# A six-layer local-attention kernel on eight cores: norms and deviations by logarithm and exponential, maxima subtracted by VectorE, a new order

## Chip, cores, metric

One Trainium2 chip (trn2), all eight cores, one batch element of 256 tokens on each; the cores don't talk to each other. The metric is device time in microseconds of the slowest core: 362.06 us before, the median of two runs (361.19 and 362.93).

## What is computed

A full attention block with layer norm, then six layers of local attention and a gated feed-forward part, then a last layer norm. All is fp32. Per layer, cut to what matters:

```python
def attn_layer(x, Wqkv, qs, ksc, Wo):
    q, k, v = split(x @ Wqkv)                  # 16 heads of 64
    q = l2norm(q) * qs                         # t / max(|t|, 1e-12), per head
    k = l2norm(k) * ksc
    q = q * cos * scale + rotate_half(q) * sin * scale
    k = k * cos / scale + rotate_half(k) * sin / scale
    return local_attention(q, k, v) @ Wo       # windows of 32, a look of 64 keys, softmax

def ffn_layer(x, g, bln, W1, b1, W2, b2):
    xn = (x - mean) / sqrt(var + 1e-5) * g + bln
    a, gate = split(xn @ W1 + b1)
    return a * gelu(gate) @ W2 + b2

for i in range(6):
    x = attn_layer(shift_tokens(x), ...) + x
    x = ffn_layer(shift_tokens(x), ...) + x
```

## The kernel before

The 256 tokens of a core are two tiles, t = 0 and t = 1, of 128 tokens on the 128 partitions. The 16 heads are worked in two halves h of 8 heads, so that one PSUM bank (128x512) holds a half of q (j = 0, 2), of k (j = 1, 3), of v, of the scores or of the context. Tile 1 looks back at the last 32 keys of tile 0; otherwise the tiles depend on each other only through the shift of tokens by one.

**A layer of one tile.** TensorE projects q and k (L483) into psA and psB and v (L491) into psC. ScalarE squares each half (L668) and stores V (L662); VectorE multiplies by the cosine and sine tables (L839, L841) and sums the squares by head (L847). GpSimd adds cosine and sine parts (L379) and scales by the inverse norm (L384). TensorE turns the result, four 128x128 transposes per half (L500); ScalarE stores it as qT or kT (L677, L684, L685). Mask (L510) and scores (L522, 16 small matmuls listed as 32) go into psA or psB; VectorE takes the maxima (L873), TensorE adds their negative to the scores by two bf16 matmuls (L532), ScalarE takes the exponential (L699). The weights are summed (L888), turned, stored and applied to V (`weigh`, L547); VectorE normalises the context (L900), TensorE turns it and applies Wo (L563). Then come residual (L906), the centring matmul (L464), the squared deviation (L653), the normalised x (L811), its transpose (L468), gain (L911), up (L572), GELU (L712), product (L918), down (L578) and the next x (L924).

**Inverse norm and deviation before.** VectorE computes 1/sqrt by an integer guess and iteration: ten small instructions of 128x16 for each half of a tile (`norm_step`, L856 to L868, the guess at L788), eight of 128x1 for each layer norm of a tile (`dev_step`, L796 to L804). The maxima are split into two bf16 parts (L878, L883) for the shift matmuls.

**V and its layout.** ScalarE stores a tile's V in two halves. When both are there, SyncE copies V from SBUF to SBUF into `Vw`, where each block of 32 queries finds its 64 keys: 6 DMAs for tile 0, 10 for tile 1 (`lay_out_v`, L340 to L344). `weigh` waits until all of a tile's copies have landed (`v_in`). SyncE issues them in its program's order, with the loads of the next weights (L323, L326) between.

**Order.** Each engine runs a fixed program. For every step there is a tuple of beats, one number per tile and half; `over_beats` walks through 216 beats per layer with tile 1 lagging by 63, and on each engine emits the steps whose beat has come. So the tables set the order in which an engine takes its steps, not a time: between engines only semaphores count. ScalarE loads another function table (L694) where GELU follows an exponential in its order or the other way round.

Of the kernel before, what the change touches and what calls it, by code (L numbers as in the profile page):

```python
# [15 lines left out]
BF16 = mybir.dt.bfloat16  # L16
# [21 lines left out]
RSQRT_BITS = 0x5F3759DF  # L38
NEWTON = 3
CUBIC = 2  # L40
NORM_OPS = 2 + 4 * CUBIC
NORM_MULTIPLE = (8 / 3) ** CUBIC
DEV_OPS = 2 + 2 * NEWTON
UNHALVED = [1.0]
for _ in range(NEWTON):
    UNHALVED.append(-2.0 * UNHALVED[-1] ** 3)
# [20 lines left out]
SCALED = (0, 1, 2, 3), (0, 1, 2, 3)  # L67

PROJECT_QK = (0, 2, 17, 36), (0, 12, 26, 36)
PROJECT_V = (13, 27), (6, 54)  # L70
TURN_QK = (57, 64, 87, 93), (75, 85, 105, 113)
MASK = (59, 95), (49, 118)
SCORE = (82, 107), (96, 124)
SHIFT = (106, 125), (109, 135)
TURN_P = (116, 135), (116, 141)
PV = (128, 144), (130, 151)
TURN_C = (142, 156), (145, 158)
WO_AT = (151, 165), (159, 163)
CENTRE = 174, 169
TURN_XN = 197, 194  # L80
UP = (201, 205), (199, 203)
DOWN = 211, 207

SQUARE = (3, 9, 25, 43), (3, 21, 31, 52)
STORE_V = (19, 80), (23, 63)
STORE_QK = (60, 71, 90, 96), (80, 90, 110, 117)
EXP = (111, 131), (112, 139)
STORE_P = (120, 139), (122, 147)
STORE_C = (145, 161), (150, 161)
SQUARE_DEV = 177, 171  # L90
GELU = 207, 204

ROTATE = (7, 15, 48, 62), (20, 29, 42, 78)
SUM_SQUARES = (4, 11, 40, 55), (16, 25, 46, 67)
NORM_STEPS = ((21, 24, 28, 30, 32, 34, 38, 44, 45, 47), (61, 65, 68, 70, 72, 73, 74, 76, 77, 78)), ((37, 39, 41, 45, 50, 55, 58, 60, 64, 66), (71, 77, 86, 91, 92, 94, 95, 97, 99, 100))
MAX = (97, 114), (103, 131)
HIGH = (101, 119), (106, 132)
LOW = (103, 122), (107, 133)
SUM_WEIGHTS = (124, 146), (115, 140)
RECIP = (133, 150), (137, 149)  # L100
NORM_CTX = (137, 152), (143, 154)
RESID = 171, 167
# [63 lines left out]
def postln_kernel(nc, d, out):  # L166
    ctx = ExitStack()
    with ctx:
# [68 lines left out]
        context, cT = P, PT  # L237

# [126 lines left out]
        def _(pool):  # L365

            for buffer in (XS[:, :, 0:1], XR[:, :, 0:1], kT[0][:], kT[1][:], Vw[0][:], Vw[1][:]):
                last = nc.gpsimd.memset(buffer, 0.0)
# [7 lines left out]
            def add(l, t, j):  # L376
                pool.wait_ge(sin_done[t], 4 * l + j + 1)
                pool.wait_ge(cos_done[t], 4 * l + j + 1)
                nc.gpsimd.tensor_tensor(qs[t][j], qs[t][j], qc[t][j % 2], ALU.add).then_inc(added[t], 1)  # L379

# [6 lines left out]
            def beat(l, t, s):  # L387
                if s in ADD[t]:
                    add(l, t, ADD[t].index(s))
                if s in SCALE_QK[t]:  # L390
                    scale_qk(l, t, SCALE_QK[t].index(s))

# [3 lines left out]
        def _(pe):  # L396
# [88 lines left out]
            def project_v(l, t, h):  # L485
                for k in range(t + 1):
                    pe.wait_ge(xs_ready[k], l + 1)
                if h == 1:
                    pe.wait_ge(v_stored[t], 2 * l + 1)
                at = 2 * INNER + h * HALF  # L490
                nc.tensor.matmul(psC[t][:, :], XS[:, l, tokens(t)], wqkv[:, l % 2, at:at + HALF], start=True, stop=True).then_inc(projv_done[t], 1)  # L491

            def turn(l, t, name, source):

                bank, done, stored, n = turn_at(l, t, name)
                need(pe, stored, n)
                if name in TURNED_IN_C:
                    pe.wait_ge(v_stored[t], 2 * l + 2)
# [4 lines left out]
            def turn_qk(l, t, j):  # L503
                pe.wait_ge(rotated[t], 4 * l + SCALED[t].index(j) + 1)
                turn(l, t, "qk"[j % 2] + str(j // 2), qs[t][j])
# [6 lines left out]
            def score(l, t, h):  # L512

                for k in range(t + 1):
                    for name in "qk":
                        _, _, stored, n = turn_at(l, k, f"{name}{h}")
                        pe.wait_ge(stored, n + 1)
                bank = psAB[t][h]
                for c in range(HALF_PAIRS):
                    for i in range(BLOCKS):  # L520
                        key = WINDOW * max(i - 1 + t, 0)
                        mm = nc.tensor.matmul(looks(bank[WINDOW * i:WINDOW * i + WINDOW, 128 * c:128 * c + 128]), qT[t][:, HALF_PAIRS * h + c, WINDOW * i:WINDOW * i + WINDOW],  # L522
                                              kT[t][:, HALF_PAIRS * h + c, :, key:key + LOOK], start=False, stop=False, skip_group_check=True)
# [12 lines left out]
            def turn_p(l, t, h):  # L536
                pe.wait_ge(exped[t], 2 * l + h + 1)
                turn(l, t, f"P{h}", P[t][:, HALF * h:HALF * h + HALF])

            def weigh(l, t, h):  # L540

                _, _, stored, n = turn_at(l, t, f"P{h}")
                pe.wait_ge(stored, n + 1)
                pe.wait_ge(v_in[t], 16 * V_LOADS[t] * (l + 1))
# [6 lines left out]
            def turn_c(l, t, h):  # L551
                pe.wait_ge(ctx_ready[t], 2 * l + h + 1)
                turn(l, t, f"C{h}", context[t][:, HALF * h:HALF * h + HALF])

            def project_out(l, t, h):
                _, _, stored, n = turn_at(l, t, f"C{h}")
                pe.wait_ge(stored, n + 1)
                if h == 0:
                    pe.wait_ge(v_stored[t], 2 * l + 2)
                    pe.wait_ge(turn_c_stored[t], len(TURNED_IN_C) * (l + 1))  # L560
                    pe.wait_ge(rest_in[l % 2], 16 * (l // 2 + 1))
# [19 lines left out]
            def beat(l, t, s):  # L581
# [10 lines left out]
                if s in SHIFT[t]:  # L592
# [429 lines left out]
```

## Time and profile before

| | us |
|---|---|
| median of the runs shown (two) | 362.06 |
| the profiled execution, its own time | 361.79 |
| its span on the slowest core (core 0) | 359.7 |
| spans of the eight cores | 355.8 to 359.7 |
| busy: TensorE, VectorE, ScalarE, GpSimd | 297.8, 291.5, 181.8, 127.4 |
| mean granted TensorE clock, by core | 0.966 to 0.976 |

The profile is of one execution on the slowest core, and its instructions carry the line numbers of the kernel. PE is TensorE, PEld its weight loads, DVE VectorE, ACT ScalarE, POOL GpSimd, SPq the DMA issues of SyncE. "Busy" counts time in which at least one instruction of the engine runs; instructions overlap by up to 0.1 us. fp32 matmuls are listed twice, so a step of 16 matmuls shows x32. The granted clock is a share of 2.4 GHz: 1.00 is 2.4 GHz, 0.50 is 1.2 GHz. Names such as psA and arena leave out the number of the tile.

### The profile page before, as it was taken

Reading aid. Unit: us, or ns where it says so; the run is one execution under the profiler, and the core shown is the slowest. Engines: PE = TensorE matmul, PEld = TensorE weight load, DVE = VectorE, ACT = ScalarE, POOL = GpSimd, SP = SyncE. Lnnn points to the kernel's source line nnn. Section 1 sums busy time; section 2 is a strip of 40 time slices with the busy share of each in tenths; the row PEclk is TensorE's granted clock in tenths of the full one; section 3 lists DMA queues with packets and bytes.
Section 4 is the critical chain, followed back from the end, with each engine's and each line's share of the span. In section 5 each row is a group of like instructions: output and inputs, shape, how many; then the busy total and the mean of one; then the engine's idle time right before and its main releaser. Section 6 shows DMA issues by size and latency. Waiting matters only on the chain.

```text
span 359.7 us, 7639 instructions; the slowest of 8 cores (355.8 to 359.7 us)
## 1 busy us (share of the span) xinstructions
PE 297.8 (83%) x2774; PEld 189.9 (53%) x2774; DVE 291.5 (81%) x834; ACT 181.8 (51%) x408; POOL 127.4 (35%) x112
## 2 busy tenths in 40 slices
PE   2899948798897888978979879889788897897952
PEld 1355523446754466744567444675446674456742
DVE  3476657999689997799986999978999779998744
ACT  0367712564734754436654357473475443665410
POOL 9261002655025632156430365502563215643000
PEclk9999997899999999999999999999999999999975
DMA  6997000045300644002670016620065000321000
GB/s 185 239 329 286 1 0 0 2 102 150 132 2 2 202 124 179 0 0 74 189 241 2 2 30 194 181 100 0 0 176 135 19 2 2 88 71 49 2 7 7
DMA packets 10692, 31.52 MB, mean 88 GB/s; under 512 B 2080, under 2 KB 2848, under 8 KB 9120
## 3 DMA queue, kind: packets, MB, share of 16 engines
q1 hardware_dynamic: 10656, 31.04, 28.9%
q8 instruction: 22, 0.36, 0.4%
q14 instruction: 14, 0.11, 0.1%
HBM read 19.89 MB, written 0.13 MB: 56 GB/s over the span
## 4 chain that ended last, share of the span: by engine, by line
DVE 52%; PE 29%; ACT 8%; issue 8%; DMA 1%; SPq 0%; DVEq 0%; ACTq 0%
DVE arena L839 7%; DVE n L847 7%; DVE arena L841 6%; DVE nm L873 3%; DVE rn L788 3%; PE psC L563 3%; DVE guess L862 3%; PE psT L500 3%; DVE guess L866 2%; ACT L694 2%; PE psC L578 2%; DVE nm_high L878 2%; PE psA L483 2%; DVE sums L888 2%; ACT kT L685 2%
## 5 line engine op out<-in xcount | busy, mean ns | idle before, releaser
L379 POOL TENSOR_TENSOR arena<-arena 128x512 f32<-128x512 f32 x48 | 60.9, 1270 | 135.9 <-DVE arena L841 135.9
L384 POOL TENSOR_TENSOR arena<-arena,rn 128x512 f32<-128x512 f32 x48 | 49.1, 1044 | 55.2 <-DVE rn L868 55.2
L500 PE MATMUL psT<-ident,arena 128*128 128x128 f32 x288 | 45.6, 282 | 14.3 <-POOL arena L384 10.0
L500 PEld LDWEIGHTS psT<-ident,arena 128*128 128x128 f32 x288 | 32.5, 142 | 32.7 <-POOL arena L384 17.3
L847 DVE TENSOR_REDUCE n<-arena 128x8 f32<-128x512 f32 x48 | 32.5, 677 | 6.9 <-ACT arena L668 6.9
L685 ACT COPY kT<-psT 64x512 f32<-64x512 f32 x48 | 27.9, 581 | 6.6 <-PE psT L500 6.1
L483 PE MATMUL psA<-wqkv,XS 128*128 128x512 f32 x48 | 27.8, 663 | 1.7 <-issue 1.0
L668 ACT ACTIVATE arena<-psB 128x512 f32<-128x512 f32 x24 | 14.4, 598 | 28.0 <-DVE n L847 26.8
L668 ACT ACTIVATE arena<-psA 128x512 f32<-128x512 f32 x24 | 14.3, 597 | 25.4 <-PE psA L483 25.3
L491 PE MATMUL psC<-wqkv,XS 128*128 128x512 f32 x48 | 26.4, 633 | 0.8 <-ACT arena L662 0.8
L677 ACT COPY arena<-psT 128x512 f32<-128x512 f32 x24 | 14.1, 586 | 24.5 <-PE psT L500 24.5
L483 PE MATMUL psB<-wqkv,XS 128*128 128x512 f32 x48 | 26.0, 625 | 0.0
L563 PE MATMUL psC<-arena,rest 128*128 128x128 f32 x192 | 25.3, 280 | 0.0
L563 PEld LDWEIGHTS psC<-arena,rest 128*128 128x128 f32 x192 | 23.1, 191 | 1.2 <-issue 1.2
L888 DVE TENSOR_REDUCE sums<-arena 128x8 f32<-128x512 f32 x24 | 16.3, 680 | 7.3 <-ACT arena L699 7.3
L862 DVE TENSOR_TENSOR guess<-rn 128x16 f32<-128x16 f32 x48 | 19.0, 395 | 0.7
L705 ACT COPY arena<-psT 128x512 f32<-128x512 f32 x24 | 14.1, 589 | 10.5 <-PE psT L500 10.3
L705 ACT COPY arena<-psC 128x512 f32<-128x512 f32 x24 | 14.0, 583 | 6.1 <-PE psC L500 6.0
L839 DVE TENSOR_TENSOR arena<-psB,tables 128x512 f32<-128x512 f32 x24 | 16.4, 684 | 0.3
L522 PE MATMUL psB<-kT,arena 128*32 128x128 f32 x384 | 13.0, 275 | 4.2 <-ACT kT L685 4.2
L839 DVE TENSOR_TENSOR arena<-psA,tables 128x512 f32<-128x512 f32 x24 | 16.4, 682 | 0.0
L841 DVE TENSOR_TENSOR arena<-psA,tables 128x512 f32<-128x512 f32 x24 | 16.3, 680 | 0.0
(118 smaller groups left out, 647.7 us busy)
## 6 DMA issues: line engine op xcount, KB each, us to landing
wqkv<-wqkv_dram SPq DMA_DIRECT2D x6, 1536.0 KB, 8.5
Vw<-arena SPq DMA_DIRECT2D x72, 128.0 KB, 2.4
rest<-rest_dram SPq DMA_DIRECT2D x6, 1045.0 KB, 5.7
Vw<-arena SPq DMA_DIRECT2D x24, 64.0 KB, 2.1
arena<-qkw_dram SPq DMA_DIRECT2D x1, 768.0 KB, 7.8
scales<-scales_dram SPq DMA_DIRECT2D x1, 768.0 KB, 13.2
arena<-vw_dram SPq DMA_DIRECT2D x1, 512.0 KB, 6.3
arena<-vb_dram SPq DMA_DIRECT2D x1, 512.0 KB, 10.4
```

Source lines behind the costliest of these rows:

```text
L379: nc.gpsimd.tensor_tensor(qs[t][j], qs[t][j], qc[t][j % 2], ALU.add).then_inc(added[t], 1)
L384: nc.gpsimd.tensor_tensor(heads(qs[t][j]), heads(qs[t][j]), rn[t][:, HALF_HEADS * j:HALF_HEADS * j + HALF_HEADS].unsqueeze(2) .to_broadcas ...
L483: nc.tensor.matmul(psAB[t][j % 2][:, :], XS[:, l, tokens(t)], wqkv[:, l % 2, at:at + HALF], start=True, stop=True).then_inc(proj_done[t], 1)
L500: mm = nc.tensor.transpose(bank[:, 128 * c:128 * c + 128], source[:, 128 * c:128 * c + 128], ident[:, :])
L563: mm = nc.tensor.matmul(psC[t][:, 0:128], rest[:, l % 2, WO + DIM * c:WO + DIM * c + DIM], cT[t][:, c, :], start=c == 0, stop=c == PAIRS - 1)
L668: nc.scalar.activation(sq[t], psAB[t][j % 2][:, :], ACT.Square).then_inc(squared[t], 1)
L685: last = nc.scalar.copy(kT[t][rows, chunks, a, front[t]:front[t] + PARTS], source[rows])
L705: nc.scalar.copy(dst, bank[:, :].rearrange("p (c t) -> p c t", t=PARTS)).then_inc(stored, 1)
L839: nc.vector.tensor_tensor(heads(qc[t][j % 2]), heads(bank[:, :]), cos.unsqueeze(1).to_broadcast([PARTS, HALF_HEADS, HEAD]), ALU.mult).then ...
L841: nc.vector.tensor_tensor(heads(qs[t][j]).rearrange("p h (a d) -> p h a d", a=2), rotated_half, sin.rearrange("p (o a d) -> p o a d", o=1, ...
L847: nc.vector.tensor_reduce(n2[t][:, HALF_HEADS * j:HALF_HEADS * j + HALF_HEADS], heads(sq[t]), AX.X, ALU.add).then_inc(summed[t], 1)
L862: op = nc.vector.tensor_tensor(g, r, r, ALU.mult)
```

## The change

- The inverse norm: GpSimd guards the sum of squares (`guard`), ScalarE takes logarithm, exponential of minus a half of it and a square (`guess_norm`), VectorE does one Newton step (two instructions).
- The deviation: ScalarE takes logarithm and exponential behind the square (`square_dev`), VectorE does three small steps instead of eight.
- The maxima are taken off by one VectorE addition from PSUM into P for each half (`shift`), the two matmuls and the split are gone, and the exponential reads P.
- The squares have two buffers per tile (the second in P).
- ScalarE loads named table sets: one with exponential and logarithm, one with GELU.
- Some waits move between steps, and all tables of beats are new. SyncE's program is the same.

```diff
-NEWTON = 3
-CUBIC = 2
-NORM_OPS = 2 + 4 * CUBIC
-DEV_OPS = 2 + 2 * NEWTON
+NORM_OPS = 2
+DEV_OPS = 3
+EXP_SET, GELU_SET = "natural_log_exp_and_others", "gelu_and_others"
-BEATS = 216
-LAG = 63
+BEATS = 8000
+LAG = 2812
-STORE_V = (19, 80), (23, 63)
+STORE_V = (2480, 4400), (1272, 3744)
...
+        squares = [(sq[t], P[t][:, HALF:INNER]) for t in range(TILES)]
...
+            def guard(l, t, h):
+                at = slice(HEADS * h, HEADS * h + HEADS)
+                pool.wait_ge(summed[t], 4 * l + 2 * h + 2)
+                nc.gpsimd.tensor_scalar(n2[t][:, at], n2[t][:, at], 1e-24, None, ALU.max).then_inc(guarded[t], 1)
...
                 act.wait_ge(centred[t], n + 1)
-                need(act, dev_ops[t], DEV_OPS * n)
                 nc.scalar.activation(csq[t][:, :], psC[t][:, 128:256], ACT.Square, accum_out=var[t][:, :]).then_inc(csq_done[t], 1)
+                use_table(EXP_SET)
+                act.wait_ge(csq_done[t], n + 1)
+                nc.scalar.activation(log_var[t][:, :], var[t][:, :], ACT.Ln, bias=eps[:, 0:1], scale=1.0 / DIM).then_inc(logged[t], 1)
+                act.wait_ge(logged[t], n + 1)
+                nc.scalar.activation(rdev[t][:, :], log_var[t][:, :], ACT.Exp, scale=-0.5).then_inc(guessed[t], 1)
...
+            def guess_norm(l, t, h):
+                at = slice(HEADS * h, HEADS * h + HEADS)
+                use_table(EXP_SET)
+                act.wait_ge(guarded[t], 2 * l + h + 1)
+                nc.scalar.activation(log_n2[t][:, at], n2[t][:, at], ACT.Ln, scale=NORM_SCALE).then_inc(norm_logged[t], 1)
+                act.wait_ge(norm_logged[t], 2 * l + h + 1)
+                nc.scalar.activation(guess[t][:, at], log_n2[t][:, at], ACT.Exp, scale=-0.5).then_inc(norm_guessed[t], 1)
+                act.wait_ge(norm_guessed[t], 2 * l + h + 1)
+                nc.scalar.activation(guess2[t][:, at], guess[t][:, at], ACT.Square).then_inc(guess_squared[t], 1)
...
+                if i == 0:
+                    dve.wait_ge(guess_squared[t], 2 * l + h + 1)
+                    op = nc.vector.scalar_tensor_tensor(out=r2, in0=r2, scalar=NORM_SCALE, in1=x, op0=ALU.mult, op1=ALU.mult)
+                else:
+                    dve.wait_ge(norm_ops[t], NORM_OPS * (2 * l + h) + 1)
+                    op = nc.vector.scalar_tensor_tensor(out=rn[t][:, at], in0=r2, scalar=-3.0, in1=r, op0=ALU.add, op1=ALU.mult)
...
-            def shift(l, t, h):
-                at = slice(HALF_HEADS * h, HALF_HEADS * h + HALF_HEADS)
-                for part_done, part_of_max, last in ((high_done, nm_high, False), (low_done, nm_low, True)):
-                    pe.wait_ge(part_done[t], 2 * l + h + 1)
-                    mm = nc.tensor.matmul(looks(psAB[t][h][:, :]), ident_h[:, :], part_of_max[t][:, at].unsqueeze(2).to_broadcast([PARTS, HALF_HEADS, LOOK]),
-                                          start=False, stop=last, skip_group_check=True)
-                mm.then_inc(shifted[t], 1)
+            def shift(l, t, h):
+                at = slice(HALF_HEADS * h, HALF_HEADS * h + HALF_HEADS)
+                dve.wait_ge(maxed[t], 2 * l + h + 1)
+                nc.vector.tensor_tensor(looks(P[t][:, HALF * h:HALF * h + HALF]), looks(psAB[t][h][:, :]),
+                                        nm[t][:, at].unsqueeze(2).to_broadcast([PARTS, HALF_HEADS, LOOK]), ALU.add).then_inc(shifted[t], 1)
```

**Order, first place: ScalarE, around the store of tile 1's second half of V** (COPY arena<-psC1 128x4x2x64). ACTIVATE arena<-psA and psB of before are squares (L668) and exponentials (L699). Before:

```order
L694 ACT_TABLE_LOAD
L699 ACTIVATE arena<-psA0 128x512
L668 ACTIVATE arena<-psB1 128x512
L705 COPY arena<-psC0 128x512
L662 COPY arena<-psC1 128x4x2x64
L699 ACTIVATE arena<-psB0 128x512
L705 COPY arena<-psC0 128x512
L677 COPY arena<-psT1 128x512
L705 COPY arena<-psT0 128x512
```

Now, with L706 the exponential, L712 the stores of turned weights and context, L700 those of kT1:

```order
L706 ACTIVATE arena<-arena 128x512
L719 ACTIVATE log_n21<-n21 128x16
L721 ACTIVATE guess1<-log_n21 128x16
L723 ACTIVATE guess21<-guess1 128x16
L712 COPY arena<-psC0 128x512
L700 COPY kT1<-psT1 64x4x128 x2
L712 COPY arena<-psT0 128x512
L692 COPY arena<-psT1 128x512
L712 COPY arena<-psT0 128x512
L676 COPY arena<-psC1 128x4x2x64
L706 ACTIVATE arena<-arena 128x512
L700 COPY kT1<-psT1 64x4x128 x2
```

The store stood ahead of tile 0's second exponential; now it stands behind the stores of tile 0's context, directly ahead of tile 1's first exponential.

**Second place: TensorE, around the weighing of tile 1's first half** (psA1<-Vw1). Before:

```order
L464 MATMUL psC0<-centre,XR 128x128
L500 MATMUL psT1<-ident,arena 128x128 x4
L500 MATMUL psC1<-ident,arena 128x128 x4
L510 MATMUL psB1<-band_h,ident_h 128x512
L522 MATMUL psB1<-kT1,arena 32x128 x16
L547 MATMUL psA1<-Vw1,arena 32x128 x16
L468 MATMUL psC0<-ident,xn0 128x128
L532 MATMUL psB1<-nm_high1,ident_h 128x512
L532 MATMUL psB1<-nm_low1,ident_h 128x512
L572 MATMUL psA0<-xg0,rest 128x128 x2
```

Now:

```order
L517 MATMUL psB1<-band_h,ident_h 128x512
L470 MATMUL psC0<-centre,XR 128x128
L528 MATMUL psB1<-kT1,arena 32x128 x16
L547 MATMUL psA1<-Vw1,arena 32x128 x16
L474 MATMUL psC0<-ident,xn0 128x128
L573 MATMUL psA0<-xg0,rest 128x128 x2
L573 MATMUL psA0<-xg0,rest 85x128
L573 MATMUL psB0<-xg0,rest 128x128 x2
L573 MATMUL psB0<-xg0,rest 85x128
L504 MATMUL psC1<-ident,arena 128x128 x4
L504 MATMUL psT1<-ident,arena 128x128 x4
L579 MATMUL psC0<-hid0,rest 128x128 x3
```

The weighing keeps its place ahead of tile 0's feed-forward part; the shift matmuls behind it are gone.

**Third place: ScalarE, between tile 0's GELU and tile 1's.** Before, from tile 0's GELU:

```order
L712 ACTIVATE gate0<-psA0,cols 85x128
L705 COPY arena<-psC1 128x512
L705 COPY arena<-psT1 128x512
L668 ACTIVATE arena<-psA0 128x512
L705 COPY arena<-psT1 128x512
L668 ACTIVATE arena<-psB0 128x512
L653 ACTIVATE csq1,var1<-psC1 128x128
L662 COPY arena<-psC0 128x4x2x64
L668 ACTIVATE arena<-psA0 128x512
L668 ACTIVATE arena<-psB0 128x512
L712 ACTIVATE gate1<-psA1,cols 128x128 x2
```

Now, the last rows before tile 1's GELU:

```order
L626 ACT_TABLE_LOAD
L719 ACTIVATE log_n20<-n20 128x16
L721 ACTIVATE guess0<-log_n20 128x16
L723 ACTIVATE guess20<-guess0 128x16
L661 ACTIVATE csq1,var1<-psC1 128x128
L664 ACTIVATE log_var1<-var1,eps 128x1
L666 ACTIVATE rdev1<-log_var1 128x1
L683 ACTIVATE arena<-psA0 128x512
L683 ACTIVATE arena<-psB0 128x512
L626 ACT_TABLE_LOAD
L730 ACTIVATE gate1<-psA1,cols 128x128 x2
```

Between the two GELUs stand now the logarithm and exponential of tile 0's norm and of tile 1's deviation, with a table load on either side.

## Rows read from the trace of the kernel before

**Rows 1.** One layer: length, busy PE, PEld, DVE, ACT, POOL, granted clock, DMA.
```profile
136.15:184.09 47.94, 41.70 (x432) 27.21 (x431) 42.60 (x123) 26.01 (x52) 18.25 (x18) 1.00 0.30 92
```
**Rows 2.** Chain that ended last: start, length, engine, output, line, count.
```profile
53.76 2.06 PE psA L483 x2
...
99.84 1.06 PE psA L483 x2
...
138.44 0.45 PE psT L500 x4
...
142.44 0.50 PE psB L532 x2
...
147.77 1.05 PE psA L483 x2
...
291.59 1.05 PE psA L483 x2
```
**Rows 3.** Groups of VectorE in that layer: busy us, mean ns, idle before.
```profile
L862 DVE TENSOR_TENSOR guess<-rn 128x16 f32<-128x16 f32 x8 | 3.2, 395 | 0.1
...
L788 DVE TENSOR_SCALAR rn<-n 128x16 int32<-128x16 int32 x4 | 2.0, 504 | 0.0
...
L900 DVE TENSOR_TENSOR arena<-psB,rinv 128x512 f32<-128x512 f32 x2 | 1.4, 692 | 0.4 <-PE psB L547 0.4
...
L864 DVE SCALAR_TENSOR_TENSOR product<-guess,n 128x16 f32<-128x16 f32 x8 | 1.4, 171 | 0.1
```
**Rows 4.** Timeline around 173 us: start, length, engine, line, instruction.
```profile
172.65 1.27 POOL L379 TENSOR_TENSOR arena<-arena 128x512 f32<-128x512 f32 x1 [1.73 <-DVE arena L841]
...
173.16 0.79 DVE L866 SCALAR_TENSOR_TENSOR guess<-product 128x16 f32<-128x16 f32 x1
```
**Rows 5.** SyncE's DMA issues in two layers, and their median time to landing.
```profile
165.53 4.80 SPq L340 DMA_DIRECT2D Vw<-arena  x6
...
175.18 2.47 SPq L340 DMA_DIRECT2D Vw<-arena  x3
...
182.00 0.59 SPq L344 DMA_DIRECT2D Vw<-arena  x1
...
223.10 1.74 SPq L340 DMA_DIRECT2D Vw<-arena  x3
...
228.71 0.59 SPq L344 DMA_DIRECT2D Vw<-arena  x1
...
Vw<-arena SPq DMA_DIRECT2D x12, 128.0 KB, 2.4
...
Vw<-arena SPq DMA_DIRECT2D x4, 64.0 KB, 2.1
```
**Rows 6.** Timeline: tile 1's second store of V, and its first weighing.
```profile
126.58 0.59 ACT L662 COPY arena<-psC 128x512 f32<-128x512 f32 x1
...
141.10 1.08 PE L547 MATMUL psA<-Vw,arena 128*32 128x128 f32 x32
```
**Rows 7.** Timeline of TensorE with idle time, and a stretch as in rows 1.
```profile
59.01 1.05 PE L483 MATMUL psA<-wqkv,XS 128*128 128x512 f32 x2
...
167.25 0.66 PE L500 MATMUL psT<-ident,arena 128*128 128x128 f32 x4 [1.17 <-POOL arena L384]
...
346.91 0.48 PE L468 MATMUL psC<-ident,xn 128*128 128x128 f32 x1 [2.57 <-DVE xn L811]
...
347.00:350.00 3.00, 2.49 (x11) 2.20 (x12) 0.41 (x1) 0.42 (x2) 0.00 (x0) 0.50 0.00 0
```
**Rows 8.** ScalarE: timeline around a table load, and the smallest group of the layer.
```profile
142.96 0.60 ACT L699 ACTIVATE arena<-psB 128x512 f32<-128x512 f32 x1 [2.27 <-PE psB L532]
143.58 1.28 ACT L694 ACT_TABLE_LOAD   x1
144.87 0.88 ACT L712 ACTIVATE gate<-psA,cols 128x128 f32<-128x128 f32 x3
...
L653 ACT ACTIVATION_READ_ACCUMULATOR csq<-psC 128x1 f32 x2 | 0.4, 194 | 0.0
```

More of the change, by code:

```diff
@@ new lines @@
+PROJECT_V = (1928, 2840), (1104, 1616)
+TURN_QK = (2600, 3480, 3944, 4200), (2632, 2968, 3224, 3712)
+MASK = (2656, 4936), (2640, 3992)
+SCORE = (4016, 5272), (3200, 4192)
+SHIFT = (4504, 4896), (3680, 5048)
+TURN_P = (5304, 5608), (3832, 4656)
+PV = (5544, 5832), (4232, 5128)
+TURN_C = (5800, 6248), (4664, 6576)
+WO_AT = (6352, 6360), (6592, 6704)
+CENTRE = 6976, 7032
+TURN_XN = 7112, 7104
+UP = (7296, 7376), (7152, 7456)
+DOWN = 7600, 7960
+SQUARE = (112, 808, 1336, 2168), (0, 200, 1344, 1800)
@@ new lines @@
+STORE_V = (2480, 4400), (1272, 3744)
+STORE_QK = (2576, 2816, 3824, 4584), (2328, 3464, 3576, 4408)
+EXP = (4776, 5272), (3848, 5024)
+STORE_P = (4784, 5624), (4968, 5272)
+STORE_C = (6312, 6408), (5288, 6048)
+SQUARE_DEV = 7504, 6352
+GELU = 7920, 7384
+ROTATE = (112, 368, 1456, 2664), (496, 1112, 1736, 3272)
+SUM_SQUARES = (144, 224, 1736, 2080), (784, 984, 1472, 1792)
+MAX = (4352, 4720), (3536, 4752)
+SUM_WEIGHTS = (5096, 5392), (4144, 5152)
+RECIP = (5288, 5856), (4400, 5248)
+NORM_CTX = (5289, 6160), (5120, 5288)
@@ new lines @@
+RESID = 6832, 5424
+NORMAL = 7800, 6248
+GAIN = 7880, 6368
+HIDDEN = 7992, 7208
+OUT = 7993, 7808
+ADD = (736, 2040, 2696, 3496), (2472, 2784, 3224, 3792)
+SCALE_QK = (1688, 2456, 3016, 4248), (2568, 3072, 3648, 5312)
+LAST_CENTRE = 2416, 6376
+LAST_SQUARE_DEV = 5016, 3760
+LAST_NORMAL = 5728, 7992
+LAST_SUM = 368, 856
+GUARD = (1096, 2472), (1992, 2848)
+GUESS_NORM = (1040, 2680), (1360, 2632)
+NORM_STEPS = ((416, 504), (2816, 2984)), ((1560, 1704), (2616, 2864))
+DEV_STEPS = (7072, 7328, 7392), (5576, 5720, 6048)
@@ L485, in project_v @@
             def project_v(l, t, h):
-                for k in range(t + 1):
-                    pe.wait_ge(xs_ready[k], l + 1)
-                if h == 1:
+                if h == 0:
+                    for k in range(t + 1):
+                        pe.wait_ge(xs_ready[k], l + 1)
+                else:
                     pe.wait_ge(v_stored[t], 2 * l + 1)
@@ L514, in score @@
                 for k in range(t + 1):
-                    for name in "qk":
-                        _, _, stored, n = turn_at(l, k, f"{name}{h}")
-                        pe.wait_ge(stored, n + 1)
+                    _, _, stored, n = turn_at(l, k, f"k{h}")
+                    pe.wait_ge(stored, n + 1)
                 bank = psAB[t][h]
@@ L551, in turn_c @@
             def turn_c(l, t, h):
+                _, _, stored, n = turn_at(l, t, f"C{h}")
+                pe.wait_ge(stored, n)
                 pe.wait_ge(ctx_ready[t], 2 * l + h + 1)
@@ L658, in store_v @@
             def store_v(l, t, h):
+                if t == 0 and h == 0:
+                    need(act, v_in[1], 16 * V_LOADS[1] * l)
                 act.wait_ge(projv_done[t], 2 * l + h + 1)
-                for k in range(t, TILES):
-                    need(act, v_in[k], 16 * V_LOADS[k] * l)
                 nc.scalar.copy(V[t][:, :, HALF_PAIRS * h:HALF_PAIRS * h + HALF_PAIRS, :].rearrange("p a c e -> p c a e"),
```

206 lines of the change are left out of this document (75 added, 131 removed).

## Prediction

> **What bounds the kernel now.** I read four views in this order. First the stretches: between two marks one layer apart TensorE is busy 41.7 of 47.9 us, VectorE 42.6, ScalarE 26.0, GpSimd 18.3, at full clock [rows 1]. No engine is full, two are nearly so. Second the chain that ended last, which gives the skeleton of the span: the first projection of tile 0 starts at 53.76, the next layer's at 99.84, then one every 47.94 us, the last at 291.59, and 68.1 us follow it [rows 2]. So 359.7 = 53.8 + 46.1 + 4 x 47.94 + 68.1, and a microsecond per layer weighs about six. Third the groups of VectorE: the small steps of the inverse norm cost up to three times what their size asks [rows 3], because some sit out a GpSimd instruction [rows 4]. Fourth, off the chain, the layout of V: SyncE issues 6 copies for tile 0 and 10 for tile 1 after the second half of V is stored [rows 5]. Today that is hidden: tile 1's V is stored at 127.2 and first weighed at 141.1, 13.9 us later [rows 6].
>
> **The change, part by part.** All per layer.
>
> Norms: the 40 norm steps on VectorE are six groups, from 3.2 us (L862) over 2.0 (L788) to 1.4 (L864), 11.8 together [rows 3]; 8 of the kind of L864 stay, 8 x 0.17 = 1.4. Eight steps that split the maxima and ten of 16 deviation steps go: 3.1 us at 0.17 each, 4.0 with their waits for GpSimd, which I take. Added are four subtractions of 128x512 from PSUM, priced by the nearest row L900, 0.69 each = 2.8 [rows 3]. VectorE: 42.6 - 11.8 + 1.4 - 4.0 + 2.8 = 31.0 us.
>
> TensorE loses eight bf16 shift matmuls, 0.50 us a pair where they follow each other [rows 2], 0.6 with the latency behind: 41.7 - 2.4 = 39.3. GpSimd gains four 128x16 guards, 0.1 to 0.5 each.
>
> ScalarE gains 16 small activations. The trace of before has none of this shape; the accumulator reads take 0.19 and a load of a table 1.28 [rows 8], so between 0.1 and 0.6 us each; I take 0.2, near the smallest: 3.2. The order now has four table loads a layer, not two, +2.6. ScalarE: 26.0 + 5.8 = 31.8, not a bound by its sum.
>
> Each load starts when the activation before it ends and the next activation starts when it ends [rows 8]. The Trainium skill (ScalarE: Activation LUTs, What ACT_TABLE_LOAD costs) puts a switch at 1.28 us for the load and about 1.38 more for a drain; the trace agrees on the first and shows no second. By that rule three switches in front of V0's store would cost up to 4 us a layer more and the time would be some 20 us above mine.
>
> If this were all, the layer would shrink to what order and waits leave of 39.3 us. I followed the new order of all four engines through one layer, each instruction placed at the later of its engine's and its inputs' times: projection 0.86 to 1.05, a block of four transposes 0.44, scores or weighing 1.0 [rows 2, 6], VectorE 0.6 to 0.7 and ScalarE 0.5 to 0.6 per 128x512. Without the V copies it closes after 39.2 us.
>
> **The step on which the forecast rests.** The new order moves ScalarE's store of tile 1's second V half to just before the exponential whose weights TensorE is about to apply, and TensorE's weighing of tile 1 stands in front of tile 0's whole feed-forward part and next projection. TensorE works in order, so a late V1 stops both tiles. The loop, from tile 0's projection (0) to the next:
> 1. To the store of V0's second half: 18.3. Projection 1.0, square 0.6, two rotations and two sums 2.5, wait for tile 1's output projection and residual 0.7, rotation 1.2, norm and deviation steps with tile 1's normalised x 1.1, its transpose and gain 0.8, gate matmuls 1.2, GELU 0.9: 10.0. Then ScalarE without a gap: V0 half, q, load 1.28, three small ones 0.6, square, k (four copies, 1.5), square, q, V1 half, square, three small ones, V0 half: 8.3. In the order before, the same stretch is 147.8 to 165.5, where SyncE starts: 17.7 [rows 2, 5].
> 2. SyncE's six issues, 4.8 in this layer [rows 5], some 3.7 at the 0.6 of one; less the last one, plus 2.4 to landing: 5.5 to 6.6; I take 5.95.
> 3. From weighing tile 0 to the store of V1's second half: TensorE does three blocks of 1.0 and five of 0.44, 5.2; latency 0.15, two copies on ScalarE 1.2: 6.55.
> 4. Ten issues: from 175.18 to the last at 182.00, or from 223.10 to 228.71, and 2.1 to landing: 8.9 or 7.7 [rows 5]; 8.35.
> 5. Weighing tile 1, tile 0's transpose, gain, up, two blocks of transposes, down, weighing: 1.0 + 0.3 + 0.4 + 1.5 + 0.9 + 0.9 + 1.0 = 6.0. Before: 141.1 to 147.8, 6.7 [rows 2, 6].
>
> Sum 45.15 us, against 47.94. In step 4 TensorE has nothing: it ends tile 1's second scores at about 33.8 and waits until 39.05, 5.2 us.
>
> **The clock.** With 2.57 us of idle TensorE before 346.91 the clock fell to half and was 0.50 from 347 to 350 [rows 7]; inside a layer the longest idle time is 1.17 us [rows 7] and the clock stays full [rows 1]. After 53.76 it took until 59.01 to come back [rows 2, 7], and a projection took 2.06 us, not 1.06 [rows 2]. So each wait of 5.2 us should let it fall, and step 5 starts at 1.2 GHz: weighing +1.0, transpose +0.15, up +1.45, and by then it is back: 45.15 + 2.6 = 47.75. That is the value I take. Bounds: no fall 45.2; half clock to the end of step 5 (+0.9, +0.9, +1.0) 50.5.
>
> **The total.** Head: the two first deviations lose ten steps and gain four small activations, 53.8 - 0.5 = 53.3. First interval 2.5 shorter than the others (before: 1.9; now three loads are absent too): 45.3. Four times 47.8 = 191.2. Tail: tile 1's last x comes 12.3 after one more layer length, where the order before had 13.8; then 6.0 to the end before (eight deviation steps of 1.7 become about 0.9): 47.8 + 12.0 + 5.2 = 65.0. Sum 354.8 of span; around it lie 2.1 us (361.8 for 359.7): 356.9, say 357. That profiled execution stands 0.3 below the median of the runs shown, 362.06, which I leave out. Within 2% of it is 354.8 to 369.3, about what a measurement of this kernel can tell from no change. In general the time is about 70.1 + 6 x layer length.
>
> **Rivals.**
> - *V is in time.* If SyncE's copies were not the wait, the layer would be the 39.2 of my walk, 305 us. For it: landing takes only 2.4 us. Against: issues are serial at 0.6 us and the semaphore counts all ten [rows 5]. Chance 0.10.
> - *V is late, the clock holds.* Layer 45.2, time 341. For it: behind the fall of rows 7 lies the thin work of the kernel's end, here it would be dense. Against: that fall took 2.6 us of idle, half of what is expected here. Chance 0.20.
> - *Slower: the clock stays at half.* If it does not return before tile 0's next projection, the layer is 50.5 and the time 373. It decides from the point where the clock is not back by tile 0's down matmuls, the first of the three pieces that then cost twice; from 347 to 350 it did not come back although TensorE was busy 2.49 of 3 us [rows 7]. Chance 0.15.
> - *The port.* VectorE's second deviation step of tile 1 comes within 0.1 us of GpSimd's scaling of q. In rows 4 a step that reads two SBUF operands lasted 0.79 and ended with GpSimd's instruction; here it would wait up to 1.0 us and carry tile 1 with it: layer 48.8, time 363. Chance 0.10. The Trainium skill (SBUF — State Buffer, Who interferes with whom) states it as an exclusive lock held for the whole instruction; rows 4 agree. By it the other norm steps are safe, since GpSimd waits for them.
> - The forecast itself, 357: 0.45.
>
> **How the numbers follow.** Faster by over 2% (below 354.8): 0.10 + 0.20 and a third of the forecast's own spread of 350 to 364: 0.45. Slower (above 369.3): most of 0.15: 0.13. Within: 0.42. The range leaves out the first rival and the far end of the third: 338 to 371. My walk leaves out small waits, so its 45.2 is a low end.
>
> **What would show it.** Right: TensorE's weighing L547 of psA in tile 1 has the longest wait of the layer, 4 to 6 us, on the V copies; SyncE starts its ten issues at ScalarE's V1 store, about 8 us before; layers of 46 to 49 us; VectorE near 31 us busy a layer and ScalarE near 32; a granted clock of 0.5 in the stretch behind each such wait, and mean clocks well under 0.966; a fall looks as in [rows 7]. Wrong: layers near 40 us, or the longest wait at another place (GELU's table load, the small activations), or small activations over 0.4 us, or a full clock throughout.

## The result, and the profile after

The changed kernel takes 376.84 us (median of 11 runs), the kernel before 362.44 (10 runs). In some runs a few cores are slowed for a time whatever the kernel, so the ratios here leave such runs out, while the medians in us are over all: the ratio is 1.036, 95% interval 1.0316 to 1.0402. Forecast were 357 us and a range of 338 to 371, so the change is slower by more than the range allowed.

The profiled execution took 375.15 us, with a span of 373.4 on its slowest core; the mean granted clock of the cores is 0.883 to 0.903, where it was 0.966 to 0.976. One layer, from one projection of tile 0 to the next, in the columns of [rows 1]:

```profile
151.66:202.14 50.48, 40.42 (x420) 29.42 (x423) 33.98 (x76) 31.25 (x70) 19.12 (x20) 0.90 0.33 90
```

VectorE does 34.0 us instead of 42.6, ScalarE 31.3 instead of 26.0: the change does what it says, and the layer is longer all the same. The waits of that layer name the place (engine, line, what it waited for; us in total, times, longest):

```profile
POOL arena L377 <- DVE arena L855: 21.5, 2, 21.4
PEld psA L547 <- DMA Vw<-arena: 7.9, 2, 5.9
PE psA L547 <- DMA Vw<-arena: 7.3, 2, 5.6
ACT gate L730 <- PE psA L573: 7.1, 2, 6.3
```

GpSimd waits because it has little to do (19.1 us of 50.5). TensorE waits for V's copies, where in the kernel before 13.9 us lay between the store of V and its weighing [rows 6]. SyncE's issues of the same layer, as in [rows 5]:

```profile
171.22 3.71 SPq L338 DMA_DIRECT2D Vw<-arena  x6
175.03 0.53 SPq L324 DMA_DIRECT2D rest<-rest_dram  x1
183.65 1.75 SPq L338 DMA_DIRECT2D Vw<-arena  x3
185.44 0.59 SPq L341 DMA_DIRECT2D Vw<-arena  x1
186.47 0.55 SPq L342 DMA_DIRECT2D Vw<-arena  x1
187.07 2.96 SPq L338 DMA_DIRECT2D Vw<-arena  x3
190.07 0.59 SPq L341 DMA_DIRECT2D Vw<-arena  x1
190.71 0.59 SPq L342 DMA_DIRECT2D Vw<-arena  x1
```

And TensorE's timeline around them, with the idle time before an instruction in brackets:

```profile
176.79 1.08 PE L547 MATMUL psA<-Vw,arena 128*32 128x128 f32 x32 [1.67 <-DMA Vw<-arena]
...
186.07 1.08 PE L528 MATMUL psB<-kT,arena 128*32 128x128 f32 x32 [0.48 <-ACT kT L700]
192.76 1.94 PE L547 MATMUL psA<-Vw,arena 128*32 128x128 f32 x32 [5.61 <-DMA Vw<-arena]
194.62 0.48 PE L474 MATMUL psC<-ident,xn 128*128 128x128 f32 x1
195.60 1.65 PE L573 MATMUL psA<-xg,rest 128*128 128x128 f32 x6 [0.50 <-DVE xg L912]
197.05 1.49 PE L573 MATMUL psB<-xg,rest 128*128 128x128 f32 x6
198.33 1.06 PE L504 MATMUL psC<-ident,arena 128*128 128x128 f32 x4
199.18 1.06 PE L504 MATMUL psT<-ident,arena 128*128 128x128 f32 x4
200.03 1.10 PE L579 MATMUL psC<-hid,rest 128*128 128x128 f32 x6
```

The weighing of tile 1 waits 5.61 us and then takes 1.94 where that of tile 0 takes 1.08; both blocks of transposes behind the up products take 1.06, where such a block takes 0.60 to 0.66 at full clock. The stretches behind the wait give the granted clock (third number from the right), as in [rows 7]:

```profile
192.80:198.20 5.40, 4.90 (x45) 4.12 (x46) 1.60 (x3) 0.87 (x3) 0.00 (x0) 0.50 0.91 262
198.40:202.10 3.70, 3.70 (x48) 3.38 (x46) 1.75 (x6) 1.17 (x2) 0.00 (x0) 0.71 0.03 13
```

Half the clock, 1.2 GHz, for the weighing and both up products, and also for both blocks of transposes; it is full again when the weighing of tile 1's second half starts at 201.06 (1.08 us). The prediction had it back at the end of the up products. The third effect is a wait of VectorE for GpSimd's instruction ("the port" in the prediction), here in the timeline of VectorE and GpSimd, as in [rows 4]:

```profile
158.16 0.22 DVE L815 SCALAR_TENSOR_TENSOR rdev<-rdev,spread 128x1 f32<-128x1 f32 x1
158.41 0.98 DVE L818 SCALAR_TENSOR_TENSOR rdev<-rdev 128x1 f32<-128x1 f32 x1
```
```profile
158.34 1.04 POOL L388 TENSOR_TENSOR arena<-arena,rn 128x512 f32<-128x512 f32 x1 [2.04 <-DVE rn L872]
```

The second deviation step starts 0.07 us after GpSimd's scaling and ends with it; in its median it takes 0.16. It does so in all five layers after the first.

Last the new work of ScalarE that stands ahead of tile 0's store of V, as in [rows 8]:

```profile
163.58 1.28 ACT L626 ACT_TABLE_LOAD   x1
164.87 0.22 ACT L719 ACTIVATE log_n<-n 128x16 f32<-128x16 f32 x1
165.12 0.22 ACT L721 ACTIVATE guess<-log_n 128x16 f32<-128x16 f32 x1
```

The load takes 1.28 and the next activation starts 0.01 behind it. A 128x16 activation takes 0.22 (the square behind these two 0.21), the 128x1 logarithm 0.29; the estimate was 0.2.

### The profile page after: what moved, and what is told of

Same layout as the page of the kernel before. It is cut to its first block, busy times and chain, and to the rows that moved or that the text cites. A ratio compares the mean times of both kernels' runs of the same rounds, so it can differ in the third digit from the quotient of the medians.

```text
span 373.4 us, 7241 instructions; the slowest of 8 cores (368.8 to 373.4 us)
## 1 busy us (share of the span) xinstructions
PE 289.9 (78%) x2708; PEld 203.9 (55%) x2726; DVE 233.1 (62%) x538; ACT 216.4 (58%) x525; POOL 132.8 (36%) x137
## 4 chain that ended last, share of the span: by engine, by line
PE 44%; SPq 15%; DVE 13%; ACT 10%; DMA 10%; issue 5%; POOL 1%; DVEq 0%; POOLq 0%; ACTq 0%
SPq L338 11%; DMA Vw<-arena 8%; PE psT L504 6%; PE psA L547 5%; PE psA L573 4%; PE psC L498 3%; PE psA L489 3%; PE psB L573 3%; PE psB L547 3%; PE psC L579 3%; DMA arena<-vb_dram 3%; PE psC L504 3%; SPq L341 3%; DVE arena L853 2%; ACT arena L676 2%
## 5 line engine op out<-in xcount | busy, mean ns | idle before, releaser
L388 POOL TENSOR_TENSOR arena<-arena,rn 128x512 f32<-128x512 f32 x48 | 50.1, 1044 | 45.0 <-DVE rn L872 43.6
L547 PE MATMUL psA<-Vw,arena 128*32 128x128 f32 x384 | 20.4, 381 | 41.7 <-DMA Vw<-arena 41.7
L504 PE MATMUL psT<-ident,arena 128*128 128x128 f32 x288 | 45.4, 289 | 1.0 <-DVE arena L901 1.0
L504 PEld LDWEIGHTS psT<-ident,arena 128*128 128x128 f32 x288 | 35.7, 150 | 15.0 <-issue 10.0
L547 PEld LDWEIGHTS psA<-Vw,arena 128*32 128x32 f32 x384 | 14.7, 151 | 46.4 <-DMA Vw<-arena 45.6
L730 ACT ACTIVATE gate<-psA,cols 128x128 f32<-128x128 f32 (+1 forms) x36 | 10.5, 362 | 40.6 <-PE psA L573 40.6
L700 ACT COPY kT<-psT 64x512 f32<-64x512 f32 x48 | 27.9, 581 | 4.5 <-PE psT L504 4.3
L712 ACT COPY arena<-psC 128x512 f32<-128x512 f32 x24 | 14.0, 582 | 28.1 <-PE psC L504 28.1
L912 DVE TENSOR_SCALAR xg<-psC,gains,cols 128x128 f32<-128x128 f32 x12 | 4.9, 410 | 36.2 <-PE psC L474 36.2
L498 PE MATMUL psC<-wqkv,XS 128*128 128x512 f32 x48 | 24.6, 595 | 0.2 <-ACT arena L676 0.2
L853 DVE TENSOR_TENSOR arena<-psA,tables 128x512 f32<-128x512 f32 x24 | 16.5, 687 | 9.1 <-ACT arena L683 9.1
L706 ACT ACTIVATE arena<-arena 128x512 f32<-128x512 f32 x24 | 15.3, 637 | 10.0 <-DVE arena L883 10.0
L919 DVE SCALAR_TENSOR_TENSOR hid<-psB,cols,gate 128x128 f32<-128x128 f32 (+1 forms) x36 | 10.4, 343 | 14.0 <-PE psB L573 14.0
L692 ACT COPY arena<-psT 128x512 f32<-128x512 f32 x24 | 14.2, 590 | 8.3 <-PE psT L504 7.7
```

Source lines behind the costliest of these rows:

```text
L388: nc.gpsimd.tensor_tensor(heads(qs[t][j]), heads(qs[t][j]), rn[t][:, HALF_HEADS * j:HALF_HEADS * j + HALF_HEADS].unsqueeze(2) .to_broadcas ...
L504: mm = nc.tensor.transpose(bank[:, 128 * c:128 * c + 128], source[:, 128 * c:128 * c + 128], ident[:, :])
L547: mm = nc.tensor.matmul(heads(psAB[t][h][WINDOW * i:WINDOW * i + WINDOW, 128 * c:128 * c + 128]), PT[t][:, HALF_PAIRS * h + c, WINDOW * i: ...
L700: last = nc.scalar.copy(kT[t][rows, chunks, a, front[t]:front[t] + PARTS], source[rows])
```

## The experiments

All times are medians, and ratios are to the kernel before, run on the same chip in the same rounds. "Layer" is the mean length of the four layers from the second projection of tile 0 to the sixth, in the profiled execution: 51.2 us in the changed kernel (from 99.71 to 304.53), 47.9 before. That is for the slowest core; where it matters, the median of the eight cores stands beside it, 50.1 in the changed kernel and 47.9 before.

**1. Tile 1's V earlier.**

```diff
-STORE_V = (2480, 4400), (1272, 3744)
+STORE_V = (2480, 4400), (1272, 1968)
```

> The changed kernel with one number of its order altered: ScalarE stores tile 1's second half of V directly behind tile 0's first exponential instead of ahead of tile 1's first. Theory (V's copies hold TensorE, and the idle time costs it its clock): the ten copies then land before TensorE comes to weigh tile 1, the waits of 4 to 6 us a layer at that weighing go, and with them the half clock behind them; what is left is the wait of 1 to 4 us at tile 0's weighing and tile 1's wait for the port. Layers of 51.3 us become 42 to 44, the time 325 to 335 us. Rival 1 (the new work on ScalarE, table loads and small activations, bounds the layer): the wait moves to another place and the time stays above 355. Rival 2 (the copies are only late because everything is late): no change, 370 or more.

Measured: 336.45 us, ratio 0.925 (0.920 to 0.931), layer 44.5, clocks 0.960 to 0.970. One number takes 40 us off. The waits at the weighing are still there, shorter:

```profile
163.46 1.08 PE L547 MATMUL psA<-Vw,arena 128*32 128x128 f32 x32 [1.63 <-DMA Vw<-arena]
176.24 1.08 PE L547 MATMUL psA<-Vw,arena 128*32 128x128 f32 x32 [2.41 <-DMA Vw<-arena]
```

Both rivals fall. The time lies just above the expected 325 to 335: tile 1 (176.24) still waits 2.4 us, for a reason that number 9 shows.

**2. Both tiles' V earlier.**

```diff
-STORE_V = (2480, 4400), (1272, 3744)
+STORE_V = (2480, 3020), (1272, 1968)
```

> As the one before, and tile 0's second half of V stored earlier too, directly behind tile 1's second square. Theory: tile 0's weighing doesn't wait either, the layer comes to 40 to 42 us and the time to 312 to 325, at nearly full clock throughout (above 0.96). Rival 1 (ScalarE bounds): the extra copy ahead of tile 1's k store costs as much as it frees, the time is that of the one before within 1%. Rival 2: no change against the changed kernel.

Measured: 323.49 us, ratio 0.891 (0.884 to 0.897), layer 42.5, clocks 0.960 to 0.978. Another 13 us, within the expected 312 to 325 (the layer is 0.5 above the expected 42); the rival of a bound on ScalarE falls.

**3. The wait stays, the clock is kept.**

```diff
             def weigh(l, t, h):
...
+                for _ in range(((6, 0), (22, 0))[t][h]):
+                    nc.tensor.matmul(psAB[t][h][:, :], ident_h[:, :], band_h[:, t].rearrange("p h k -> p (h k)"), start=True, stop=True, skip_group_check=True)
                 pe.wait_ge(v_in[t], 16 * V_LOADS[t] * (l + 1))
```

> The changed kernel with matmuls nobody reads (6 of 128x512 in bf16 ahead of the first weighing of tile 0, 22 ahead of that of tile 1, some 0.22 us each), so TensorE works while V's copies are on their way; the copies are as late as before. It tells the clock from the wait. Theory (2.6 to 4 us of each layer are half clock): layers of 51.3 become 47.5 to 49, the time 350 to 362 us, the granted clock stays above 0.95. Rival (the clock only shows that TensorE idles and costs nothing that the wait doesn't cover): clock full, time within 1% of the changed kernel's 376, or above it.

Measured: 356.10 us, ratio 0.983 (0.978 to 0.988), layer 47.0, clocks 0.972 to 0.980. Adding 28 matmuls to a layer makes it 4.2 us shorter on the slowest core (median of the cores 50.1 to 46.8). The same instructions as in the timeline above (TensorE of this kernel; L575 is the up product and L581 down), now at full clock:

```profile
186.88 1.08 PE L549 MATMUL psA<-Vw,arena 128*32 128x128 f32 x32 [0.68 <-DMA Vw<-arena]
187.89 0.33 PE L474 MATMUL psC<-ident,xn 128*128 128x128 f32 x1
188.73 0.93 PE L575 MATMUL psA<-xg,rest 128*128 128x128 f32 x6 [0.51 <-DVE xg L914]
189.49 0.83 PE L575 MATMUL psB<-xg,rest 128*128 128x128 f32 x6
190.16 0.60 PE L504 MATMUL psC<-ident,arena 128*128 128x128 f32 x4
190.59 0.60 PE L504 MATMUL psT<-ident,arena 128*128 128x128 f32 x4
191.03 0.83 PE L581 MATMUL psC<-hid,rest 128*128 128x128 f32 x6
```

From the weighing to the next projection (192.81) it is 5.9 us, as in every middle layer of every core here; it is 9.3 in the layer shown of the changed kernel, and my walk had 6.0. The copies land no earlier than before; from SyncE's first issue for tile 1 to its weighing it is 8.5 us in the mean of all cores' middle layers, and 8.2 in the changed kernel, because in some layers the added matmuls end last. So the gain is the clock alone, and it is as much as or more than what a layer got longer by (3.3 us on the slowest core, 2.2 in the median).

**4. The port.**

```diff
-NORM_STEPS = ((416, 504), (2816, 2984)), ((1560, 1704), (2616, 2864))
+NORM_STEPS = ((864, 868), (2816, 2984)), ((1560, 1704), (2616, 2864))
```

> The changed kernel with VectorE's two norm steps of tile 0 moved behind tile 1's two deviation steps, so that GpSimd's scaling of q, which waits for them, can't run while the deviation steps are taken. Theory (the second deviation step waits about 0.8 us for GpSimd's instruction, and tile 1 and with it the layer comes later by that): the step L818 takes 0.16 instead of 1.0 us, the layer is 0.5 to 0.9 us shorter, the time 3 to 5 us shorter than that of the changed kernel, 371 to 373. Rival (that wait lies beside the wait for V, which SyncE's copies set anyway): L818 gets short, the time stays within 0.3% of 376.

Measured: 375.44 us, ratio 1.029 (1.020 to 1.037), layer 51.1. The step is short and GpSimd's scaling comes behind it:

```profile
209.71 0.16 DVE L818 SCALAR_TENSOR_TENSOR rdev<-rdev 128x1 f32<-128x1 f32 x1
```

The interval overlaps that of the changed kernel (1.032 to 1.040), and the slowest core's layer is as long. But the slowest core is the one whose copies happened to take longest, and that hides the effect. From tile 0's projection (by the timeline, which has it 0.07 us before the chain's start in the table further on) to SyncE's first issue it is 18.98 us on all cores in three middle layers (19.2 in the fourth), where it is 19.64 (19.9) in the changed kernel; the median of the eight cores' layers is 49.5 against 50.1; and the median core of an execution has a span of 366.0 to 367.5 us in all four executions, and of 369.3 or more in every execution of the changed kernel. The wait of L818 stands in five layers, and 5 x 0.66 is 3.3 us. So the port costs each of those layers 0.66 us, within the expected 0.5 to 0.9; only the time of the slowest core does not show it clearly. Number 7 asks again.

**5. The new arithmetic in the old order.** All beats of the kernel before, and for the new steps:

```diff
+GUARD = (14, 57), (33, 70)
+GUESS_NORM = (17, 60), (34, 72)
+NORM_STEPS = ((21, 24), (63, 65)), ((37, 39), (75, 77))
+DEV_STEPS = (182, 184, 186), (173, 176, 179)
```

> The new arithmetic in the old order: all beats of the kernel before (216 a layer, lag 63, V stored at 80 and 63), the new steps put in where the old ones stood. It parts the two halves of the change. Theory (the arithmetic is a gain, the order gives it back through V's copies): V's copies stay hidden, the clock stays full, the layer gets shorter than 47.94 by what VectorE's 11 us less open up, and an order made for another kernel limits it: layers of 43 to 46, time 335 to 352 us. Rival (the new activations and table loads, or the subtraction on VectorE, lengthen the path): 362 or slower in the old order too.

Measured: 365.64 us, ratio 1.009 (1.006 to 1.012), layer 48.7. By the time the rival was right; the expected 335 to 352 is missed. VectorE is busy only 34.5 us of a layer, and V's copies hold nobody. The chain that ended last goes through ScalarE (start, length, engine, output, line):

```profile
157.19 1.28 ACT L632
...
158.49 0.38 ACT gate L736
...
161.45 1.28 ACT L632
162.74 0.22 ACT log_n L725
```

In the order made for VectorE's iteration, both loads of a table and the logarithm lie on the path, in a place of my choice. And TensorE loses its clock here too, behind idle times of 1.28 and 0.96 us (L504 projects v, L553 weighs):

```profile
172.39 0.39 PE L523 MATMUL psA<-band_h,ident_h 128*128 128x512 bf16 x1 [1.28 <-DVE arena L861]
...
174.21 1.92 PE L504 MATMUL psC<-wqkv,XS 128*128 128x512 f32 x2
176.05 1.81 PE L553 MATMUL psA<-Vw,arena 128*32 128x128 f32 x32
```

At full clock they take 1.02 and 1.08. Two layers, with length and granted clock as in [rows 1]:

```profile
196.00:244.70 48.70, 39.48 (x424) 26.98 (x423) 34.55 (x76) 31.34 (x70) 19.09 (x20) 0.96 0.30 93
244.70:292.10 47.40, 38.19 (x424) 26.43 (x423) 34.67 (x76) 31.34 (x70) 19.10 (x20) 1.00 0.22 63
```

Of the 32 middle layers of the eight cores, the 9 at full clock throughout are 47.4 us long and the 23 with such a fall 48.7 to 49.9; before it was 47.9 in all. So in the old order the new arithmetic gives 0.6 us a layer as long as the clock holds, far from the 2 to 5 expected, and the half clock takes back more. The old order doesn't set what the arithmetic can give.

**6. Half of V's copies.** `lay_out_v` copies only the first of each pair of heads, 3 and 5 DMAs, and `V_LOADS`, the number that `weigh` waits for, is lowered to match; the other half of `Vw` stays zero, so the kernel leaves that part of the attention out.

```diff
-                for a in range(2):
+                for a in range(1):
```

> The changed kernel with only the copies of the first half of each head pair (3 for tile 0 and 5 for tile 1 instead of 6 and 10); the other half of Vw is left as cleared, so this part of the attention is left out. Theory (the serial issue of the copies by SyncE is what TensorE waits for): V1 lands about 3.1 us earlier after its store and V0 1.9 us, the wait at tile 1 falls to some 2.5 us, at tile 0 to 0 to 1, the clock falls less often; layers of 51.3 become 43 to 46.5, time 332 to 350. Rival (the landing of a copy, 2.4 us, and not the number is what counts): at most 2% less than 376.

Measured: 333.31 us, ratio 0.914 (0.908 to 0.921), layer 42.7. The landing of a copy is 2.4 us as ever, only their number fell (and with it the bytes). It is the serial issue that TensorE waits for, not the landing of one copy.

**7. Both stores early and the port.** The edits of 2 and 4 together.

> Both stores of V early and VectorE's norm steps behind tile 1's deviation steps: the run with both stores early and the one for the port put together. Theory (the port's wait is on the path once V isn't): 0.5 to 1 us a layer less than with the stores alone, 323.5 becomes 317 to 321. Rival: the same within 0.5%, as the norm steps that now come later delay GpSimd by as much.

Measured: 322.73 us, ratio 0.890 (0.887 to 0.893), against 0.891 in number 2. By the time the rival is right, and the expected 317 to 321 is missed. Again the slowest core hides what each layer shows. The layers in which TensorE waits least for copies are alike on the cores, and in number 2 they are 40.78 us long (projections of tile 0, from the chain that ended last):

```profile
173.99 1.07 PE psA L489 x2
...
214.77 1.07 PE psA L489 x2
```

In number 7 they are 40.12:

```profile
175.93 1.06 PE psA L489 x2
...
216.05 1.06 PE psA L489 x2
```

The port's wait is worth 0.66 us a layer here too. The other layers of the slowest core, up to 44.8 us long by late copies, swamp it.

**8. The kernel before with tile 1's V late.**

```diff
-STORE_V = (19, 80), (23, 63)
+STORE_V = (19, 80), (23, 111)
```

> The kernel before with one number altered: ScalarE stores tile 1's second half of V directly ahead of tile 1's first exponential, as the changed kernel does, and nothing else of the change. Theory (this placing alone brings wait and half clock): the store comes 7 to 10 us later, the ten copies land 2 to 5 us after TensorE comes to weigh tile 1, the clock falls in most layers, layers of 47.9 become 51 to 56, time 380 to 410. Rival (before, the copies have 13.9 us and would still be in time or nearly so): within 2% of 362.

Measured: 404.36 us, ratio 1.114 (1.110 to 1.118), layer 54.7, clocks 0.915 to 0.923. TensorE's two weighings of tile 1 in two layers:

```profile
152.58 1.93 PE L547 MATMUL psA<-Vw,arena 128*32 128x128 f32 x32 [4.50 <-DMA Vw<-arena]
207.97 1.94 PE L547 MATMUL psA<-Vw,arena 128*32 128x128 f32 x32 [5.35 <-DMA Vw<-arena]
```

Wait and half clock come with this one placement, without anything else of the change. The time is within the expected 380 to 410.

**9. A version that beats both.** Number 7, and SyncE loads the next `rest` weights behind tile 1's copies.

```diff
                 lay_out_v(l, 0)
+                lay_out_v(l, 1)
                 if 1 <= l < LAYERS - 1:
                     for t in range(TILES):
                         sp.wait_ge(w2_done[t], l)
                     load_rest(l + 1)
-                lay_out_v(l, 1)
```

> Both stores of V early, the norm steps behind the deviation steps, and SyncE loads the next layer's rest weights behind tile 1's copies of V instead of between the two tiles' copies. In the run before, layers in which nothing waits for the copies take 40.1 to 40.7 us and the others 42 to 44.8, and copies land after up to 7.0 us. Theory (the megabyte of weights is in the DMA engines ahead of tile 1's copies and delays them): landing goes back to 2 to 3 us, all middle layers come to 40 to 41.5, the time 312 to 319 us. Rival (the layers differ for another reason, as the load now collides with the 1.5 MB of the next projection's weights and tile 0's copies): 322 to 324, as before.

Measured: 315.12 us, ratio 0.870 (0.868 to 0.872), layer 40.6, clocks 0.969 to 0.978. One middle layer:

```profile
172.00:212.10 40.10, 37.63 (x423) 26.54 (x423) 33.12 (x76) 31.20 (x70) 19.12 (x20) 1.00 0.42 114
```

In numbers 1 and 9 the small copies of tile 1 land after (median, last number)

```profile
Vw<-arena SPq DMA_DIRECT2D x24, 64.0 KB, 5.8
```
```profile
Vw<-arena SPq DMA_DIRECT2D x24, 64.0 KB, 2.1
```

and 4.3 in number 7, from which number 9 differs by this edit alone. So the megabyte of weights, once the copies came right behind its issue, delayed them. That is most of what was left in numbers 1, 2 and 7. Time and layer are as expected, 312 to 319 and 40 to 41.5.

**10. Tile 0's V alone earlier.**

```diff
-STORE_V = (2480, 4400), (1272, 3744)
+STORE_V = (2480, 3020), (1272, 3744)
```

> The changed kernel with tile 0's second half of V stored early and tile 1's left where the change put it: the counterpart of the run with tile 1's alone. Theory (the two waits add up in the layer's loop): tile 0's wait of 1.7 to 3.6 us and the half clock behind it go, tile 1's wait with its half clock of 2.6 us stays; layers of 51.3 become 47 to 49.5, the time 350 to 365, the granted clock 0.90 to 0.93. Rival (tile 1's wait takes up what tile 0's gives, as its copies are set by something else): within 1% of the changed kernel's 376.

Measured: 363.43 us, ratio 1.002 (0.998 to 1.005). From the changed kernel, tile 0's store gives 13 us, tile 1's 40, both 53: they add up, as two terms of one loop do. The time is within the expected 350 to 365.

## Why the prediction missed

Which wait bounds the kernel was forecast rightly; the sum for the loop was 3.6 us a layer too short, and six times that is about the 20 us by which the time missed. Two steps failed. The half clock was priced at 2.6 us behind tile 1's wait, on the premise that the clock is back at the end of the up products, and at nothing behind tile 0's wait; by number 3 and the table it cost 3.1 and, in two layers of three, 1.3 to 1.4. And the port's wait was left out of the sum as a rival of its own; it cost 0.66. The rest, about 1.5 us, are small waits and longer issues that a walk leaves out. The five steps in three layers of the changed kernel (projections at 99.71, 151.66, 202.14 and 253.70; SyncE's starts and the weighings between them):

| step | forecast | measured | mean |
|---|---|---|---|
| 1 to V0's store | 18.3 | 19.56, 19.56, 19.58 | 19.6 |
| 2 V0's copies | 5.95 | 6.77, 5.57, 5.86 | 6.1 |
| 3 to V1's store | 6.55 | 8.14, 6.86, 8.29 | 7.8 |
| 4 V1's copies | 8.35 | 8.75, 9.11, 8.77 | 8.9 |
| 5 to the projection | 6.0 + 2.6 | 8.73, 9.38, 9.06 | 9.1 |
| layer | 47.75 | 51.95, 50.48, 51.56 | 51.3 |

- **What bounds the kernel, and where the change bites:** right. Tile 1's weighing has the longest wait of TensorE, 5.6 us against 5.2; numbers 1, 6 and 8 show placement and serial issue to be the cause.
- **Step 1, 1.3 short.** The port was put aside as a rival with a chance of 0.10. In the trace L818 waits 0.8 us in every layer after the first; without it SyncE starts 0.66 earlier (number 4). The rest are small waits. What failed is treating as a rival what adds to the forecast.
- **Step 3, 1.2 short.** I had the clock fall only at tile 1's wait. At tile 0's it also fell in two of the three layers: the weighing at 227.58 takes 1.70 us after 1.97 idle, the one at 176.79 takes 1.08 after 1.67. With the clock kept the step is 6.8 to 6.9 us, with the fall 8.1 and 8.3. The prediction names no wait of tile 0 and gives its half clock no price.
- **Step 5, 0.5 short.** At full clock it is 5.9 us by number 3, so the half clock costs 9.1 - 5.9, 3.1 us unrounded, where 2.6 was priced: the transposes behind the up products, and in the layer shown the down product too (1.10 instead of 0.83), still ran at half. With what it cost in step 3 the half clock is 4.0 us a layer in the mean of the three layers, against 2.6; that is the term most mis-sized.
- **Steps 2 and 4, 0.7 short together.** SyncE's issues vary; I took the mean of two layers (8.9 and 7.7, which is 8.3 and not 8.35).
- **The conversion to the total** held: 70.1 + 6 x 51.2 is 377.3, and the execution with this layer took 375.15.
- **The arithmetic.** Small activations and table loads as priced. The Trainium skill's second part of a table switch, about 1.38 us of drain (ScalarE: Activation LUTs, What ACT_TABLE_LOAD costs), shows in this trace no more than in the one before: 0.01 us from load to activation. VectorE is at 34.0 us a layer, not 31.0: the durations that I took away overlap each other. All durations of a layer together fell by 11.8 us (49.2 to 37.4), the busy time by 8.6.
- **The walk without V's wait,** 39.2 us, was near: 40.1 to 41.2 in number 9. The rival "V is in time" had a near price, 305 us against 315, and the wrong premise.
- **The range** ended at 371 because each extreme was taken from one mechanism. All of them, clock, port and longer issues, lengthen the same loop, and I summed none.

How much the new arithmetic gains over the old one in an order as good is not settled: number 5, with 0.6 us a layer at full clock, is one placement in an order made for something else. Number 7 shows that arithmetic and order together are worth 11%, once V's stores stand where the copies need them; number 9 makes it 13% with SyncE's loads moved too, which no run gives the kernel before.

## What to carry to other kernels

When an order is rewritten, list the transfers that each moved step sets off, and compare the time that they need (issues in series, then landing) with the time that the new order leaves them; an engine whose own work is short can still be the one whose place in the queue matters. When a wait leaves TensorE idle, look at the granted clock of what follows it, and price that stretch from rows at either level, since it may cost as much as the wait; useless matmuls in the gap separate the two in one run. Effects that lie in the same loop are added, not weighed against each other as rivals. And where the slowest core is slow by chance, a small effect is read from one step of the loop or from the median core, not from the time: both did show the port.

## What was not expected of the hardware

- Giving TensorE 28 matmuls more in a layer, whose results nobody reads, makes the kernel 5% faster (ratio 0.983 against 1.036): the granted clock stays at 1.00 in the layers, where it was 0.87 to 0.90.
- Here the length of one idle stretch did not tell whether the clock falls. In number 5 it fell to half in 23 of 32 middle layers with no idle stretch of TensorE over 1.28 us; in number 1 a weighing ran at full clock after 3.13 us:

```profile
210.29 1.08 PE L547 MATMUL psA<-Vw,arena 128*32 128x128 f32 x32 [3.13 <-DMA Vw<-arena]
```

- Even a 128x1 instruction of VectorE with two SBUF operands waited for GpSimd (0.98 instead of 0.16 us), as it does one of 128x16 in [rows 4]; taking that wait away gained 0.66 us in each layer that had it.
- A 64 KB copy within SBUF that takes 2.1 us to land took 5.8 in number 1 and 4.3 in number 7, in the median, with a 1 MB load issued ahead of it.
